# Routed expert layers in tiles of at most three blocks, narrow tiles first, with a trimmed layer 1

## The diff under test

An expert with m blocks now has ceil(m/3) tiles; 3*ceil(m/3) - m of them (at most two) are narrow and come first, the rest are wide. The last wide tile of an expert runs layer 1 over 320 columns instead of 384 where its last block holds at most 64 rows; ScalarE, VectorE and layer 2 still take all of it. The table of places, the packed word and the loops of every engine follow. GpSimd counts its finished adds in a register.

```diff
@@ VectorE: sizes and bounds
+            meanwhile(dve.tensor_scalar(parts_i[:, 0, :], parts_i[:, 2, :], 43.0, 86.0, ALU.mult, ALU.add), 5)
+            meanwhile(dve.tensor_scalar(parts_i[:, 0, :], parts_i[:, 0, :], 7, None, ALU.logical_shift_right), 6)
+
+            dve.tensor_copy(parts[:, 0, 1:E + 1], parts_i[:, 0, :]).then_inc(dve_step, 1)
+            steps[0] += 1
+            meanwhile(dve.scalar_tensor_tensor(parts[:, 1, 1:E + 1], parts_i[:, 0, :], float(WIDE), parts_i[:, 2, :],
+                                               ALU.mult, ALU.subtract), 7)
...
+            dve.tensor_tensor(wides[:, :], parts[0:1, 0, 1:E + 1], parts[0:1, 1, 1:E + 1], ALU.is_gt
                               ).then_inc(dve_step, 1)
+            dve.tensor_scalar(half_i[:, :], blocks_i[0:1, 0, :], P // 2, None, ALU.bitwise_and).then_inc(dve_step, 1)
...
+            dve.tensor_scalar(trims[:, :], half_i[:, :], 0.0, -31.0, ALU.is_equal, ALU.mult).then_inc(dve_step, 1)
...
             dve.tensor_scalar(row_in[:, :, :], table, -1.0, 0.0, ALU.add, ALU.max).then_inc(slots_ready, 1)
...
+            dve.scalar_tensor_tensor(bounds[:, 0:E], word[:, :], 2.0, trims[:, :], ALU.mult, ALU.add
+                                     ).then_inc(bounds_ready, 1)
@@ GpSimd (VectorE and ScalarE loop alike)
             for e in range(E):
-                _, t1, odd, more, _ = expert_bounds(pool, e)
-
-                odd1 = pool.value_load(bounds[0:1, 1, e:e + 1], min_val=0, max_val=E)
-                with pool.If(odd):
-                    tile(t0, e, t0 * 2 + odd0, WIDE)
+                _, t1, narrow = expert_bounds(pool, e)
+                with pool.If(narrow):
+                    tile(t0, e, 2)
                 with pool.Else():
-                    tile(t0, e, t0 * 2 + odd0, 2)
-                with pool.If(more):
-                    with pool.Fori(t0 + 1, t1) as t:
-                        tile(t, e, t * 2 + odd1, 2)
+                    tile(t0, e, WIDE)
+                with pool.If(narrow // 2):
+                    tile(second(t0), e, 2)
+                rest = pool.snap(t0 + 1 + narrow // 2, max_val=TMAX)
+                with pool.If(rest < t1):
+                    with pool.Fori(rest, t1) as t:
+                        tile(t, e, WIDE)
@@ TensorE
-            def tile(t, e, n, width):
+            def tile(t, e, n, width, cut):
 
+                w = width * P - cut
...
                 for j in range(RING):
-                    layer1(t, n, j, width)
+                    layer1(t, n, j, w)
...
-                    with pe.If_ne(is_odd[n], 0):
-                        tile(pe.snap(first_tile[n], min_val=0, max_val=TMAX - 1), e, n, WIDE)
-                    with pe.If_lt(first_narrow[n], end_narrow[n]):
-                        with pe.Fori(first_narrow[n], end_narrow[n]) as t:
-                            tile(t, e, n, 2)
+                    with pe.If_lt(first_tile[n], first_wide[n]):
+                        with pe.Fori(first_tile[n], first_wide[n]) as t:
+                            tile(t, e, n, 2, 0)
+                    with pe.If_lt(first_wide[n], first_short[n]):
+                        with pe.Fori(first_wide[n], first_short[n]) as t:
+                            tile(t, e, n, WIDE, 0)
+                    with pe.If_lt(first_short[n], end_tile[n]):
+                        tile(pe.snap(first_short[n], min_val=0, max_val=TMAX - 1), e, n, WIDE, P // 2)
```

## What the kernel has to compute

```python
x = x + _L0_conv_ref(_ln_c(x), ...)
t = _to_tokens(x)
t = t + _L0_ffn_ref(_ln_t(t), Wg, W1, b1, W2, b2)
...
gate = softmax(xt @ Wg)                  # 8 experts
topv, topi = top_k(gate, 2)
topv = topv / (sum(topv) + 1e-06)
...
for e in range(E):
    h = gelu(xt @ W1[e] + b1[e])         # 256 -> 1024
    ye = h @ W2[e] + b2[e]               # 1024 -> 256
    out = out + ye * scores[:, e:e + 1]
```

## The kernel as it stood

| | |
|---|---|
| timed runs, median (lowest, highest) | 394.11 us (393.2, 394.75) |
| span of the profiled execution | 391.8 us |
| TensorE matmul, busy | 358.1 us, 91% |
| VectorE, ScalarE, GpSimd, busy | 257.1, 253.7, 180.8 us |
| first layer 1 matmul of the experts starts | 162.18 us |
| last layer 2 matmul starts | 377.68 us |
| gelu instructions (line 826), 8 for each tile | 136, so 17 tiles |
| of these over 384 columns | 16, so 2 wide tiles |

### One profiled run, no edit

How to read it: one execution, slowest core, us unless ns; L and a number is a source line. 1 busy time by engine, 2 the same in 40 slices (tenths; PEclk the granted TensorE clock), 3 DMA queues, 4 the chain that set the end, 5 groups by cost and what they waited for, 6 DMA issues and landing times.

```text
span 391.8 us, 8350 instructions
## 1 busy us (share of the span) xinstructions
PE 358.1 (91%) x2500; PEld 324.4 (83%) x2501; DVE 257.1 (66%) x650; ACT 253.7 (65%) x555; POOL 180.8 (46%) x233
## 2 busy tenths in 40 slices
PE   5989978999999988799999999999999999999950
PEld 4435456888788977799999999999999999999950
DVE  5859378688676899466539556894467764944530
ACT  1496557668666777486559656887568865875520
POOL 5800000002005555505776765777566547756562
PEclk9999999999999968999999999999999999999995
DMA  7810000000003377523833483375733734333342
GB/s 266 281 47 2 0 1 2 0 2 0 0 3 109 119 297 252 195 90 94 234 67 46 107 229 56 59 238 118 224 66 57 228 68 69 55 56 61 51 63 32
DMA packets 22966, 38.63 MB, mean 99 GB/s; under 512 B 2576, under 2 KB 17296, under 8 KB 22800
## 3 DMA queue, kind: packets, MB, share of 16 engines
q1 hardware_dynamic: 14896, 25.41, 19.1%
q0 software_dynamic: 8032, 12.82, 18.4%
HBM read 28.85 MB, written 9.37 MB: 98 GB/s over the span
## 4 chain that ended last, share of the span: by engine, by line
PE 74%; DVE 10%; ACT 5%; issue 4%; POOL 4%; DMA 1%; POOLq 0%; DVEq 0%; ACTq 0%
PE banks L1287 12%; PE banks L1289 12%; PE banks L1288 12%; PE banks L1627 9%; PE banks L1631 9%; PE banks L1629 8%; PE banks L1402 3%; PE banks L1325 3%; PE banks L1586 2%; ACT prob L683 2%; POOL xg L531 1%; DVE expx L924 1%; ACT pt_hi L692 1%; PE banks L1472 1%; DVE hot_q L1087 1%
## 5 line engine op out<-in xcount | busy, mean ns | idle before, releaser
L826 ACT ACTIVATE h_raw<-banks,b1t 128x256 f32<-128x256 f32 (+1 forms) x136 | 68.1, 501 | 64.4 <-PE banks L1289 64.4
L1233 DVE TENSOR_TENSOR h_lo<-h_raw,h_hi 128x256 fp32r<-128x256 f32 (+1 forms) x136 | 58.7, 439 | 65.8 <-ACT h_hi L829 64.6
L1627 PE MATMUL banks<-w_hi,h_hi 128*128 128x256 f32 x288 | 83.0, 288 | 0.5 <-DVE h_lo L1233 0.5
L1631 PE MATMUL banks<-w_hi,h_lo 128*128 128x256 f32 x288 | 81.4, 283 | 0.0
L1629 PE MATMUL banks<-w_lo,h_hi 128*128 128x256 f32 x288 | 81.4, 283 | 0.0
L579 POOL DMA_INDIRECT out_rows<-y_out,idx_out x36 | 65.8, 1827 | 32.5 <-DVE y_out L1224 22.3
L1287 PE MATMUL banks<-x_hi,w_hi 128*128 128x256 f32 (+1 forms) x272 | 79.0, 290 | 0.5 <-DVE x_lo L1263 0.5
L1289 PE MATMUL banks<-x_hi,w_lo 128*128 128x256 f32 (+1 forms) x272 | 78.6, 289 | 0.0
L1288 PE MATMUL banks<-x_lo,w_hi 128*128 128x256 f32 (+1 forms) x272 | 78.6, 289 | 0.0
L531 POOL DMA_INDIRECT xg<-xn_rows,idx_in x57 | 59.3, 1041 | 27.8 <-POOL idx_in L525 16.3
L829 ACT ACTIVATE h_hi<-banks,b1t 128x256 fp32r<-128x256 f32 (+1 forms) x136 | 68.1, 501 | 0.0
(11 more groups left out here) (220 smaller groups left out, 661.4 us busy)
## 6 DMA issues: line engine op xcount, KB each, us to landing
w_raw<-in_w SPq DMA_DIRECT2D x16, 1024.0 KB, 7.9
xn_rows<-xn SPq DMA_DIRECT2D x2, 1056.0 KB, 4.7
x<-in_x_tok SPq DMA_DIRECT2D x4, 512.0 KB, 6.2
out_rows<-x SPq DMA_DIRECT2D x1, 2048.0 KB, 9.3
b2b<-in_b SPq DMA_DIRECT2D x1, 1024.0 KB, 4.8
xg<-xn_rows,idx_in POOLq DMA_INDIRECT x57, 3.3
out_rows<-y_out,idx_out POOLq DMA_INDIRECT x36, 3.9
out_rows<-x POOLq DMA_DIRECT2D x1, 384.0 KB, 3.2
```

The lines of the kernel that those rows point to most:

```text
L826: act.activation(h_raw[j % RING][:, 0:w], banks[:, j % RING, 0:w], ACT.Gelu, bias=bias)
L1233: dve.tensor_tensor(h_lo[:, j, 0:w], h_raw[j % RING][:, 0:w], h_hi[:, j, 0:w].bitcast(F32), ALU.subtract).then_inc(h_split, 1)
L1627: pe.matmul(out, h_hi[:, j, r], w_hi[e % 2][:, c], start=j == 0 and i < 2, stop=False, skip_group_check=width == WIDE)
L1631: ins = pe.matmul(out, h_lo[:, j, r], w_hi[e % 2][:, c], start=False, stop=j == HJ - 1, skip_group_check=width == WIDE)
```

## On the chip

Run time went up by 0.91%.

Over ten timed runs each, the changed kernel took 398.07 us (396.2 to 401.31), the kernel before 394.7 us (392.85 to 395.93): a ratio of 1.0091, interval 1.0058 to 1.0124. The forecast was 389.0 us, a gain. Ratios with their intervals are formed from fast runs alone and are not the quotients of the medians beside them.

What follows compares the result with a forecast made beforehand. TensorE was taken to bound the expert stage. The terms -2.2 -0.6 -0.8 -2.6 +0.3 +0.6 summed to -5.3 us, so 389.0 us was predicted, range 385.6 to 392.4.

Steps and rivals of the forecast that it cites:

- more branches and register moves: Expert loop: computing bounds later hides behind the first gather; the added branches and moves may cost 0.3 us in all.
- the third scatter: Kernel's end: if the last expert has six blocks, 1.6 us plus 0.3 us issue; chance a third, so +0.6 us.
- The gain in the tiles: Expert stage: tile merging, the wait of VectorE, the trim and added branches together, forecast as 5.9 us less.
- Merging three narrow tiles into two wide ones: Experts with six blocks: 34.8 for 35.9 us, so 1.1 us less each; two certain, -2.2 us.
- the last pair: Last two experts, sharing 8 blocks as 4+4, 2+6 or 6+2: on average another -0.6 us.
- The trim: Layer 1 of last wide tiles: 1.3 us less per trimmed expert, half of four or five by chance; -2.6, ends 0 and -6.
- Weight splits moved to other tiles: Expert tiles that also split weights: some 0.4 us for a narrow tile, moving to other tiles, about zero net.
- One wait for a scatter: VectorE's wait that made one narrow tile 12.75 us: may vanish with fewer tiles, -0.8 us.
- The way to the other side: No trim, last expert wide, wide tiles' scatters delaying the next narrow tile 0.8 us at five changes: about 395 us; slower 0.03.

## Looking back

### Why the prediction was wrong

The main cause of the slowdown: the change does save work, but it put two new costs beside it that together outweigh the gain. One is a jump of TensorE, the first time that it goes past the loop's code, which the change made longer, with a stretch at half clock behind it (4.4 us together). The other is a third scatter in the last tile (4.0 us). With both removed and the rest of the change kept the kernel took 390.53 us against 395.26 before, ratio 0.9913 (0.9879 to 0.9947), so 3.4 us faster by the ratio and 4.7 by the medians; as changed it took 398.07 against 394.7.

**The step that failed most: the price of the added code.** The prediction gave "more branches and register moves" 0.3 us. They cost nearly nothing; the code that lies between them did. TensorE's loop now has three tile bodies for each of two experts: narrow (two blocks), wide (three) and trimmed. From expert 0's last wide tile to expert 1's first it has to jump over a trimmed body and a narrow body. The branch over the narrow body took 3.57 us in one profile of the changed kernel and 3.37 in the other; no other branch in their expert stages took over 0.37 us. Matmuls stood still for 2.6 to 2.9 us, no instruction of TensorE started in between, and a 16 KB instruction transfer ran during the branch and landed 1.5 us before it ended. With the trimmed body of experts 0, 2, 4 and 6 left out, which never run it, the same branch took 0.37 us, there was no idle time, and the kernel took 392.39 us (ratio 0.9955, for 1.0084). With the test and branch of that body kept around one register move the ratio was 0.9938. So it is the code in between and not the added branch. That the long branch waited for this transfer is the reading that fits; no record links the two, and whether the length of the jump or the place of its target decides was not tried. The Trainium skill, "Runtime: NRT & Kernel Launch", section "Instruction fetch mechanics", says that each engine prefetches its code in order in 16 KiB blocks and that a taken branch out of what is loaded has to wait for a fetch. This first visit agrees with it, with 3.4 to 3.6 us for the branch. Later rounds show no such wait: from expert 2's narrow tile to expert 3's wide one is a longer jump, and that tile took 17.63 us with no idle time ahead.

**The half clock was not in the sum.** Before the change the granted clock was 1.00 in every expert tile, and the prediction has no term for it. After the idle time it fell to half, 1.2 GHz, for 3.4 us, 0.5 to 0.8 us after the matmuls had started again, and the wide tile there took 19.27 us for 17.59: 1.7 us more. "TensorE: Matmul & The Clock Gate" in the Trainium skill, Part 1, says that the clock falls to 1.2 GHz after idle time. The rows agree: in all three profiles with this idle time the half clock follows it, and in the three variants without it the clock is 1.00 there.

**The tail was priced too low.** The prediction put the third scatter at one instruction, 1.9 us, and counted a third of it for the chance of a wide last tile: 0.6 us. The last expert had six blocks, and the tail grew from 13.84 to 17.88 us, so 4.0 us. The scatter itself gives 1.9 of it; the rest lies behind the last scatter, where GpSimd's drain took 6.86 us in all four profiles with three scatters in the last tile, and 4.30, 3.87 and 3.87 us with two. With the last expert in narrow tiles again the kernel took 394.74 us, ratio 1.0008, for 398.37 in the same rounds.

**The gain in the tiles came near its forecast, in part by luck.** The forecast was 5.9 us less in the expert stage. It took 215.77 us before and 215.42 after; the two wide tiles around the jump took 39.62 us with the idle time, 35.18 without it. With these 4.4 us set apart the gain is 4.8 us. Its parts were less exact:
- Merging three narrow tiles into two wide ones: forecast 1.1 us for each expert with six blocks. Two wide tiles take 35.18 us (17.59 each), three narrow ones 35.92, so 0.74. The forecast used a wide tile of 17.38 us that had a narrow one behind it; ahead of a wide tile TensorE has one more block to turn. There were three such experts, since the last pair turned out as two and six blocks.
- The trim: forecast 1.3 us each, in two experts by chance. A trimmed tile takes 16.11 us, 1.3 less than 17.38 and 1.5 less than 17.59 (one turned block less for the next tile is in it). Three experts had it; that it was not two was luck.
- Weight splits moved to other tiles: forecast as zero net, at 0.4 us for a narrow tile. Five narrow tiles that split weights before took 11.95 to 12.26 us. After the change the first tile of all, now narrow, took 13.01 us, and 12.7 to 13.1 in five of six profiles of the changed kernel and its variants (12.04 in the sixth). The narrow tile of the sixth expert took 13.2 us in all six, in the first of them with a 1.29 us issue wait of VectorE. Against 11.96 us the two are 2.3 us that the sum did not have; their cause was not isolated.
- One wait for a scatter, which had made a narrow tile 12.75 us, did vanish.

**The way to the other side named the wrong mechanism.** It expected scatters of wide tiles to hold up the next narrow tile five times by 0.8 us. VectorE waited 0.94 us for them once.

In sum: 4.8 us of gain, less 4.4 for the jump with its clock and 4.0 for the tail; before rounding that is 3.7 us slower from the start of the expert stage on. The medians of the whole kernel give 3.4.

### What to carry to other kernels

A variant of a loop body is not free because it is seldom run: on an engine without slack, look at what each first jump skips, read how long its branches take, and keep variants that never run out of the way of the first pass. An idle stretch of TensorE should be priced with the clock behind it. Where the last tile is chosen by data, price the tail for each shape: merging three narrow tiles into two wide ones gains 0.7 us in the middle of this kernel and costs 4.0 us at its end.

### What the runs showed of the hardware

- One taken branch of TensorE held it for 3.37 to 3.57 us, in the three profiles whose loop has the trimmed body between expert 0's wide tile and expert 1's. All its other branches in the expert stage, in seven profiles, took at most 0.37 us.
- GpSimd's drain at the end of the kernel depends on the scatters of the last tile: 6.86 us after three, to the hundredth in four profiles, and 3.87 to 4.30 us after two. In the changed kernel the last DMA packet ended at 391.8 us, before the drain began at 392.5. Whether it is their number or their bytes was not tried.
- The 16 KB instruction transfers stop early in the expert loop: the last ones end at 209.0 us before and 236.5 us after the change, with jumps of several bodies still to come and no idle time at them.
- The start of the expert stage moved between 161.05 and 166.20 us in six profiles of variants with nearly the same code ahead of it. The execution with 166.20 had a mean clock of 0.83 over its first 40 us, the one with 163.54 had 0.91, and the one before the change (162.19) 1.00. One profile is too little to compare whole spans by.
